# One DRAM row per token and choice for the FFN results of a four-layer chain, in place of three accumulators

## The chip, the cores and the metric

One Trainium2 chip, one core. The metric is the device time of one launch in microseconds, the median of several runs. The profile and the trace come from one profiled launch; "the span" is the time from its first to its last recorded instruction.

## The reference

The input x has 4 batches of 512 tokens of 256 float32 numbers. Four residual layers follow each other: x += attn_a(LN(x)), x += ffn(LN(x)), x += attn_b(LN(x)), x += ffn(LN(x)). The change touches the two FFN layers and what stands next to them. The heart of an FFN:

```python
scores = softmax(xt @ Wg.T)                    # 16 experts in 4 groups
gidx   = top_k(group_max(scores), 2)           # 2 groups of 4
topi   = top_k(masked(scores, gidx), 4)        # 4 experts for each token
h = silu(einsum('td,eid->eti', xt, W1)) * einsum('td,eid->eti', xt, W3)
expert_out = einsum('eti,edi->etd', h, W2)     # inner width 176
y = einsum('etd,te->td', expert_out, combine)  # weights of the 4 choices
z = silu(xt @ Ws1.T) * (xt @ Ws3.T) @ Ws2.T    # shared expert, width 352
return y + z
```

Each of the 2048 tokens has four choices, so there are 8192 rows of results in each FFN, and the output of a token is x + z + the sum of its four weighted rows.

## The kernel before

The two FFNs are called f (after attention a) and h (after attention b). Tokens lie in 16 tiles of 128 (four to a batch). All engines are programmed by hand with semaphores; SyncE (SP) issues the plain DMAs in the order of its program, GpSimd (POOL) the indirect ones.

**Attention a** runs as 32 slots (4 batches by 8 groups). For every slot n up to 23, SP (`sp_attn`, L434 to L446) waits until slot n's scores are done and loads the operands of slot n+8 with eight DMAs (`sp_stacks`, L388 and L397). After slots 2, 6, 10, ... it also moves the row maxima of half a batch, tile `mT`, to where TensorE reads them (`sp_move_maxima`, L379, two DMAs); the first scores of a later slot (PE L1682) need them. Behind the operands SP zeroes DRAM: a spare part of `x_slots` once (L440) and the accumulators of both FFNs (L445, 22 DMAs of 512 KB, one per slot).

**An FFN** sorts its tokens by expert. POOL scatters each token's row (256 numbers of LN(x) with the slot ids, weights and the token number) to `x_slots` in DRAM, sorted by expert: 64 indirect DMAs L685 (16 tiles by 4 choices, two in flight on semaphores `scat0` and `scat1`). SP loads the sorted rows in 72 tiles of 128 rows (`sp_ffn_slots`, L468, L470, L471) into 8 row buffers; eight of the tiles are mixed, 64 rows each of two experts. The first load waits for 40 scatters, the 25th for all 64. TensorE works on tiles in pairs: transposes (L1967), first layer (L1992), second layer (L2025, L2028). DVE weighs a tile's result into one of 8 buffers (L1476, tile `xnT`), after it has worked out with six to nine operations (`where`) which DRAM row each result goes to.

POOL then adds the result to one of three accumulators in DRAM with an accumulating indirect DMA (L701):

```python
if s >= ACCS:                      # the accumulator's last scatter has landed
    pool.wait_ge(sm(f"store{i % XR}"), ...)
pool.indirect_dma_start(y_acc[f][s % ACCS], dest[...], yt[...], compute_op=ALU.add)
```

There are 80 of them in each FFN, since a mixed tile needs two: each accumulator holds one row per token, and a scatter must not meet the same token twice. The first accumulator is filled with x + z beforehand (`store_x`, L489, four DMAs of 512 KB, three before the first tile load and one before the fifth). Before them SP puts empty rows behind each expert's region (L498, 16 DMAs from DRAM to DRAM of 64 rows). POOL issues 52 of the 64 scatters of x, then one result and two scatters of x in turn, then the other results.

**At the end of an FFN** SP waits for all results and loads the three accumulators of each batch (`sp_ffn_back`, L534, twelve DMAs of 512 KB). After f, the sum `back` + `back2` is DVE's for the first batch (L1237) and POOL's for the other three (L646, one operation for each token tile); DVE adds it to x (L1241) and takes the statistics for the next LayerNorm. After h DVE does all of it, and SP stores the output in four DMAs.

Of the kernel before, what the change touches and what calls it, by code (L numbers as in the profile page):

```python
# [23 lines left out]
P = 128  # L24
# [52 lines left out]
LATE_FIRST = 12  # L77
# [23 lines left out]
def build(nc, ins, out):  # L101
    ctx = ExitStack()
    with ctx:
# [28 lines left out]
        xm = xg[:, :, E:E + 2 * TOPK].rearrange("p q (a k) -> p q a k", a=2)  # L132
        x_row = xg[:, :, E + 2 * TOPK]
# [42 lines left out]
        c_f = sb("c_f", [P, 128 + 16 + 256 + NP + 2 * MIXED + 16 + XR + NT + 6])  # L176
# [9 lines left out]
        back = arena[:, o_p:o_p + NT * E].rearrange("p (t e) -> p t e", t=NT)  # L186
        back2 = arena[:, o_p + NT * E:o_p + 2 * NT * E].rearrange("p (t e) -> p t e", t=NT)
# [23 lines left out]
        dest = sb("dest", [P, NP], I32)  # L211
        where_k = sb("where_k", [P, 4, TOPK])
        where_n = sb("where_n", [P, 2, 4])
        slot_id = sb("slot_id", [P, NJ])
        slot_w = sb("slot_w", [P, NJ])
        first_row = sb("first_row", [P, NP], I32)
        pad_row = sb("pad_row", [P, NE], I32)
# [9 lines left out]
        y_acc = {f: [nc.dram_tensor(f"y_{f}{a}", (ROWS + 4 * P, E), F32).ap() for a in range(ACCS)] for f in "fh"}  # L227
# [18 lines left out]
        nowhere = c_f[:, o:o + XR]  # L246
        rows_i = c_f[:, o + XR:o + XR + NT]
        o += XR + NT
# [78 lines left out]
        def loads(q):  # L327


            return row_loads(q, NJ) + (2 if q % 2 == 0 else 1)  # L330
# [82 lines left out]
        def sp_attn(sp, s):  # L413
# [20 lines left out]
            for n in range(SLOT_N - G):  # L434
# [28 lines left out]
        def sp_ffn_slots(sp, f):  # L463
# [23 lines left out]
            def store_x(b):  # L487
                sp.wait_ge(sm("e_z_free"), TB * (b + 1) + past(f, NT))
# [11 lines left out]
            for b in range(B - 1):  # L500
                store_x(b)
# [3 lines left out]
            for j in range(NJ):  # L505
                if j == 4:
                    store_x(B - 1)
# [1634 lines left out]
```

## Time and profile before

| what | us |
|---|---|
| median of 3 runs (lowest to highest) | 1337.76 (1335.95 to 1340.88) |
| the profiled launch: device time | 1341.73 |
| the profiled launch: span | 1340.0 |
| attention a: slots | 112 to 316 |
| seam (output projection, gate) | 316 to 388 |
| FFN f, first scatter to last result | 388 to 659 |
| way back to attention b | 659 to 692 |
| attention b and its seam | 692 to 1043 |
| FFN h | 1043 to 1313 |
| last sums and stores | 1313 to 1340 |

Over the span TensorE is busy 1145.8 us (86%), DVE 874.6 (65%), POOL 689.8 (51%) and ScalarE 542.2 (40%). The mean granted TensorE clock is 0.934 of the full 2.4 GHz. The profiled launch is 3.97 us above the median of the runs, and its device time 1.73 us longer than its span. Bounds of stages are rounded to whole microseconds.

How to read the rows below: in a timeline a row has the start, the time taken, the engine, the line of the kernel, the operation, the tile written and the tile read, and in brackets the idle time of that engine before it with what ended it. "SPq" and "POOLq" are the sequencers. The chain of waits is the work that ended last, followed back from the end; a row "DMA a<-b" in it is time in which the chain waited for that transfer.

### The profile page before, as it was taken

Reading aid. Unit: us, or ns where it says so; the run is one execution under the profiler, and the core shown is the slowest. Engines: PE = TensorE matmul, PEld = TensorE weight load, DVE = VectorE, ACT = ScalarE, POOL = GpSimd, SP = SyncE. Lnnn points to the kernel's source line nnn. Section 1 sums busy time; section 2 is a strip of 40 time slices with the busy share of each in tenths; the row PEclk is TensorE's granted clock in tenths of the full one; section 3 lists DMA queues with packets and bytes.
Section 4 is the critical chain, followed back from the end, with each engine's and each line's share of the span. In section 5 each row is a group of like instructions: output and inputs, shape, how many; then the busy total and the mean of one; then the engine's idle time right before and its main releaser. Section 6 shows DMA issues by size and latency. Waiting matters only on the chain.

```text
span 1340.0 us, 26055 instructions
## 1 busy us (share of the span) xinstructions
PE 1145.8 (86%) x8706; PEld 614.8 (46%) x8706; DVE 874.6 (65%) x2067; ACT 542.2 (40%) x846; POOL 689.8 (51%) x841
## 2 busy tenths in 40 slices
PE   6888999998899699999368799999878996999990
PEld 2343443442655366565244344444337553666650
DVE  5688898882585245555388799999757732555543
ACT  2124777779431122222022377777864111222210
POOL 4352344444025567777463345554540556877771
PEclk9897999999889799999788899999998997999995
DMA  4424333320825478987654422222026256898868
GB/s 142 148 87 127 111 118 113 114 70 3 279 78 147 140 176 159 161 159 131 143 172 153 149 57 59 54 61 53 15 111 182 80 148 172 181 156 158 157 87 262
DMA packets 145875, 169.84 MB, mean 127 GB/s; under 512 B 20240, under 2 KB 130768, under 8 KB 145232
## 3 DMA queue, kind: packets, MB, share of 16 engines
q1 hardware_dynamic: 115856, 128.79, 33.4%
q0 software_dynamic: 29184, 38.36, 16.9%
q8 instruction: 73, 1.20, 0.4%
q10 hardware_dynamic: 704, 1.02, 0.2%
q14 instruction: 58, 0.48, 0.1%
HBM read 93.29 MB, written 76.18 MB: 126 GB/s over the span
## 4 chain that ended last, share of the span: by engine, by line
PE 56%; DVE 17%; DMA 12%; ACT 6%; issue 5%; SPq 3%; POOL 2%; POOLq 0%; ACTq 0%; DVEq 0%
PE pair_ps L1992 11%; PE o_ps L1757 9%; DMA x_slots<-y_sb,slot_i 8%; ACT arena L845 4%; DVE nm L1119 4%; PE pair_ps L2025 4%; DVE bm L1119 3%; PE pair_ps L2028 3%; PE t_ps L1783 2%; PE pair_ps L1707 2%; PE pair_ps L1588 2%; PE pair_ps L1999 2%; PE pair_ps L1687 2%; PE pair_ps L1712 2%; PE pair_ps L1682 2%
## 5 line engine op out<-in xcount | busy, mean ns | idle before, releaser
L845 ACT ACTIVATE arena<-pair_ps 128x1024 f32<-128x1024 f32 x320 | 322.9, 1024 | 130.7 <-PE pair_ps L1682 75.7
L625 POOL TENSOR_SCALAR_AFFINE_SELECT arena<-arena 128x512 f32<-128x512 f32 (+1 forms) x320 | 175.0, 547 | 241.3 <-ACT arena L845 240.8
L1119 DVE TENSOR_REDUCE nm<-pair_ps 128x2 f32<-128x1024 f32 (+1 forms) x192 | 232.8, 1222 | 34.0 <-PE pair_ps L1731 30.0
L685 POOL DMA_INDIRECT x_slots<-y_sb,slot_i x128 | 124.6, 973 | 171.4 <-DVE slot_i L1317 94.3
L1757 PE MATMUL o_ps<-arena 128*9 128x512 f32 (+7 forms) x2048 | 177.1, 441 | 4.2 <-POOL arena L625 4.1
L1992 PE MATMUL pair_ps<-arena 128*128 x512 | 169.9, 474 | 2.0 <-ACT arena L896 2.0
L1119 DVE TENSOR_REDUCE bm<-pair_ps 128x8 f32<-128x1024 f32 x128 | 155.3, 1217 | 4.5 <-PE pair_ps L1731 1.0
L701 POOL DMA_INDIRECT y_f<-xnT,dest x80 | 124.6, 1558 | 42.6 <-issue 20.9
L701 POOL DMA_INDIRECT y_h<-xnT,dest x80 | 125.3, 1567 | 40.3 <-issue 22.9
L1459 DVE TENSOR_TENSOR arena<-arena,pair_ps 128x128 f32<-128x128 f32 x144 | 41.5, 288 | 122.0 <-ACT arena L901 122.0
L1992 PEld LDWEIGHTS pair_ps<-arena 128*128 128x128 f32 x512 | 94.9, 197 | 44.0 <-issue 7.0
L901 ACT ACTIVATE arena<-pair_ps 128x176 f32<-128x176 f32 x144 | 45.7, 317 | 146.4 <-PE pair_ps L1992 130.0
L1476 DVE TENSOR_SCALAR xnT<-pair_ps,slot_w 128x256 f32<-128x256 f32 x144 | 64.7, 480 | 42.9 <-PE pair_ps L2030 25.8
L1934 PE MATMUL pair_ps<-arena 128*128 128x512 f32 (+1 forms) x192 | 91.7, 623 | 0.0
L1731 PE MATMUL pair_ps<-c_b 64*128 64x128 bf16 (+1 forms) x1280 | 85.4, 211 | 0.0
L1731 PEld LDWEIGHTS pair_ps<-c_b 64*128 64x128 bf16 x1280 | 61.0, 98 | 33.3 <-issue 4.2
L1707 PE MATMUL pair_ps<-arena 48*128 48x512 bf16 x256 | 51.2, 394 | 22.5 <-ACT arena L845 18.4
L1682 PE MATMUL pair_ps<-arena 51*128 51x512 bf16 x256 | 51.3, 396 | 15.3 <-DVE bm L1119 7.3
L1757 PEld LDWEIGHTS o_ps<-arena 128*9 128x9 f32 (+1 forms) x2048 | 39.1, 93 | 53.2 <-issue 30.7
L2025 PE MATMUL pair_ps<-arena 128*128 x224 | 59.2, 387 | 0.0
L896 ACT ACTIVATE arena<-t_ps 128x512 f32<-128x512 f32 x36 | 21.5, 597 | 92.4 <-PE t_ps L1967 92.4
L892 ACT ACTIVATE sil<-pair_ps 128x512 f32<-128x512 f32 (+1 forms) x24 | 14.3, 596 | 104.8 <-PE pair_ps L1934 100.2
(275 smaller groups left out, 2011.5 us busy)
## 6 DMA issues: line engine op xcount, KB each, us to landing
arena<-x_slots SPq DMA_DIRECT2D x128, 132.5 KB, 3.5
arena<-in_w SPq DMA_DIRECT2D x4, 2816.0 KB, 19.0
arena<-q_a SPq DMA_DIRECT2D x64, 96.0 KB
arena<-q_b SPq DMA_DIRECT2D x64, 96.0 KB
y_f<-hw SPq DMA_DIRECT2D x11, 512.0 KB, 2.9
y_h<-hw SPq DMA_DIRECT2D x11, 512.0 KB, 2.9
arena<-in_w SPq DMA_DIRECT2D x2, 2048.0 KB, 17.1
arena<-y_f SPq DMA_DIRECT2D x8, 512.0 KB, 8.9
```

The costliest lines, as they stand in the source:

```text
L625: pool.affine_select(p, p, pattern, ALU.is_ge, 0.0, base=0, channel_multiplier=-1)\
L685: pool.indirect_dma_start(x_slots, bass.IndirectOffsetOnAxis(ap=slot_i[:, t, k:k + 1], axis=0), y_sb[:, t, :], None).then_inc(sm(f"scat{n ...
L701: pool.indirect_dma_start(y_acc[f][s % ACCS], bass.IndirectOffsetOnAxis(ap=dest[:, to:to + 1], axis=0), yt[:, j % XR, :], None, compute_op ...
L845: act.activation(p_ring[:, U % RING, :], pair_ps[:, pair_at("T", n, u)].rearrange("p a c -> p (a c)"), ACT.Exp, scale=SCALE).then_inc(sm(" ...
L1119: dve.tensor_reduce(dst, src, X, ALU.max, negate=not 2 <= u < 4).then_inc(sm("t_max_done"), 1)
L1682: mm = pe.matmul(ps, k_of(s, g, h, KM, 0, P), q_of(g, h, KM, 0, T), start=True, stop=True, skip_group_check=True)
L1707: pe.matmul(ps, q_of(g, h, KQ, 3 * P, T), k_of(s, g, h, KQ, 0, T), start=True, stop=False, skip_group_check=True)
L1731: mm = pe.matmul(blocks[:, :, 64 * half:64 * half + 64], mask_h[lo:lo + 64, half * P:half * P + P], ident_b[lo:lo + 64, lo:lo + 64].unsque ...
L1757: mm = pe.matmul(o_ps[32 * h:32 * h + vw, T - c:T], v_all[:, g, TB * b + j, v0:v0 + vw], p_ring[:, U % RING, a:a + c], start=j == 0, stop= ...
L1934: mm = pe.matmul(st_ps[0:m, k % 2, 512 * a:512 * a + 512], ws13[:, a, e, r:r + m], xnT_all[:, e, b * T:(b + 1) * T], start=e == 0, stop=e ...
L1992: mm = pe.matmul(s_ps[:, j % 2, 0:2 * INTER], xgT[:, j // 2 % 2, j % 2, c, :], w13[:, c, ds(e, 1), :].rearrange("p a i -> p (a i)"), start ...
L2025: pe.matmul(st_ps[:, h, 512:512 + E], hsT[:, h, :], w2[:, 0, ds(e, 1), :].rearrange("p a d -> p (a d)"), start=True, stop=False, skip_grou ...
```

## The change

The results of an FFN no longer meet in DRAM. Each FFN gets a tensor `y_rows` with one row for each token and choice (8192 rows, and 1024 spare rows for empty slots). A result goes by a plain indirect DMA to its own row, so it waits for no other result, and a mixed tile needs one scatter instead of two: 72 in each FFN. The row carries its destinations along (268 numbers instead of 265), so `where` needs four operations. The sum over choices is made at the end: all four rows of a token are loaded (4 KB in one piece), halves are added, then quarters, then x, which stays in SBUF.

So `store_x`, the accumulators' zeroes and the empty rows behind each region (L498) are gone. In their place the whole of `x_slots` is zeroed during attention a: 65 DMAs of 549 KB, three in each slot up to 16 and two in slots 17 to 23, where there was one of 512 KB. All 64 scatters of x stand ahead of the first result. At the end 8.4 MB are loaded in each FFN instead of 6.3 MB: after f in four DMAs of 2 MB, after h in eight of 1 MB. The load of the last batch waits until x of the first batch is summed, whose buffer it takes. After f DVE sums the first batch; for the others POOL adds the halves, one operation of 2048 elements for each batch. After h DVE does it by pairs of token tiles, and SP stores the output in eight DMAs.

```diff
-REGION = ROWS + HALF
+REGION = ROWS
-EW = E + 2 * TOPK + 1
-ACCS = 3
+EW = E + 3 * TOPK
+Y_ROWS = ROWS * TOPK + P * XR
@@ sp_attn
-                if s == "a" and n == 0:
-                    sp.dma_start(x_slots[EMPTY:EMPTY + 4 * P, :].rearrange("(a p) e -> p a e", p=P),
+                for i in range(n, SLOT_ROWS // (4 * P) if s == "a" else 0, SLOT_N - G):
+                    sp.dma_start(x_slots[i * 4 * P:(i + 1) * 4 * P, :].rearrange("(a p) e -> p a e", p=P),
                                  zero.unsqueeze(1).to_broadcast([P, 4, EW])).then_inc(sm("cleared"), 16)
-                if s == "a" and n < 22:
-                    f, a = "fh"[n % 2], 0 if n < 2 else 1 if n < 12 else 2
-                    first = ROWS if n < 2 else (n // 2 - 1) % 5 * 4 * P
-                    sp.dma_start(y_acc[f][a][first:first + 4 * P, :].rearrange("(a p) e -> p a e", p=P),
-                                 zero[:, 0:E].unsqueeze(1).to_broadcast([P, 4, E])).then_inc(sm("cleared"), 16)
@@ sp_ffn_slots
-            sp.wait_ge(sm("e_pads"), 1 + past(f, 1))
-            for e in range(NE):
-                row = sp.value_load(pad_row[0:1, e:e + 1], min_val=0, max_val=EMPTY - HALF)
-                sp.dma_start(x_slots[ds(row, HALF), :], x_slots[EMPTY:EMPTY + HALF, :]).then_inc(sm("padded"), 16)
             sp.wait_ge(sm("e_order"), 1 + past(f, 1))
-            for b in range(B - 1):
-                store_x(b)
-            sp.wait_ge(sm("padded"), 16 * NE * (1 + past(f, 1)))
...
             for j in range(NJ):
-                if j == 4:
-                    store_x(B - 1)
@@ sp_ffn_back
+            rows = y_rows[f][0:ROWS * TOPK, :].rearrange("(t p k) e -> p t k e", p=P, k=TOPK)
             for b in range(B):
-                for a, to in ((0, x_sb), (1, back), (2, back2)):
-                    rows = y_acc[f][a][b * T:(b + 1) * T, :].rearrange("(t p) e -> p t e", p=P)
-                    sp.dma_start(to[:, b * TB:(b + 1) * TB, :], rows).then_inc(sm(f"load{2 * b + a % 2}"), 16)
+                if b == B - 1:
+                    sp.wait_ge(sm(f + "_x"), TB)
+                if f == "f":
+                    sp.dma_start(back[b], rows[:, b * TB:(b + 1) * TB]).then_inc(sm(f"load{2 * b}"), 16)
+                else:
+                    for u in (0, 2):
+                        sp.dma_start(back[b][:, u:u + 2], rows[:, b * TB + u:b * TB + u + 2])\
+                            .then_inc(sm(f"load{2 * b + u // 2}"), 16)
@@ pool_back
-            for t in range(TB, NT):
...
-                pool.tensor_tensor(back[:, t, :], back[:, t, :], back2[:, t, :], ALU.add).then_inc(sm("back_sum"), 1)
+            for b in range(1, B):
+                pool.wait_ge(sm(f"load{2 * b}"), 16 * loads(2 * b))
+                pool.tensor_tensor(back[b][:, :, 0:2, :], back[b][:, :, 0:2, :], back[b][:, :, 2:4, :], ALU.add)\
+                    .then_inc(sm("back_pool"), 1)
@@ pool_ffn
-                scatter_out(outs.index((j, 0)))
-                if j in MIX:
-                    scatter_out(outs.index((j, 1)))
+                pool.indirect_dma_start(y_rows[f], bass.IndirectOffsetOnAxis(ap=dest[:, j:j + 1], axis=0),
+                                        yt[:, j % XR, :], None).then_inc(sm(f"store{j % XR}"), 16)
...
-            for n in range(TH * TOPK, EARLY_T * TOPK + LATE_FIRST):
+            for n in range(TH * TOPK, NT * TOPK):
                 scatter(n)
-            late = range(EARLY_T * TOPK + LATE_FIRST, NT * TOPK)
             for j in range(NJ):
                 result_out(j)
-                for n in late[2 * j:2 * j + 2]:
-                    scatter(n)
@@ dve_sum, dve_last
+        def dve_sum(dve, f, b, u, n):
+            t, part = TB * b + u, back[b][:, u:u + n]
+            dve.tensor_tensor(part[:, :, 0, :], part[:, :, 0, :], part[:, :, 1, :], ALU.add).then_inc(sm("back_sum"), n)
...
+            dve.tensor_tensor(x_sb[:, t:t + n, :], x_sb[:, t:t + n, :], part[:, :, 0, :], ALU.add).then_inc(sm(f + "_x"), n)
```

In attention a, on SP, this stood behind slot 2 before (`arena<-q_a` and `arena<-k_a` are the operands of a later slot, `hw` is the tile of zeroes, `mT` the row maxima):

```order
L388 DMA arena<-q_a 48x1024
L397 DMA arena<-k_a 24x512
L397 DMA arena<-k_a 16x512
L397 DMA arena<-k_a 8x512
L445 DMA y_f<-hw 128x4x256
L379 DMA arena<-mT 3x8x512 x2
L388 DMA arena<-q_a 48x1024
```

And now, at the same place:

```order
L385 DMA arena<-q_a 48x1024
L394 DMA arena<-k_a 24x512
L394 DMA arena<-k_a 16x512
L394 DMA arena<-k_a 8x512
L437 DMA x_slots<-hw 128x4x268 x3
L376 DMA arena<-mT 3x8x512 x2
L385 DMA arena<-q_a 48x1024
```

Three zeroing transfers stand ahead of the maxima on SP's queue, where one stood. On POOL, FFN f read as follows before (`AFFINE_SELECT` is attention's mask, `xnT` the weighed results, `dest` their rows):

```order
L625 AFFINE_SELECT arena<-arena 128x4x128
L685 DMA x_slots<-y_sb,slot_i 34304x265 x52
L701 DMA y_f<-xnT,dest 2560x256
L685 DMA x_slots<-y_sb,slot_i 34304x265 x2
L701 DMA y_f<-xnT,dest 2560x256
L685 DMA x_slots<-y_sb,slot_i 34304x265 x2
```

And now, with the way back behind it:

```order
L608 AFFINE_SELECT arena<-arena 128x4x128
L666 DMA x_slots<-y_sb,slot_i 33280x268 x64
L672 DMA y_f<-xnT,dest 9216x256 x72
L626 TENSOR_TENSOR arena<-arena 128x4x512
L626 TENSOR_TENSOR y_sb<-y_sb 128x4x512
L626 TENSOR_TENSOR arena<-arena 128x4x512
L695 MEMSET arena 128x256
L637 MEMSET arena 128x4096
```

The twelve late scatters of x moved ahead of the results, and the twelve additions of a token tile (L646 before) became three.

## Rows read from the trace of the kernel before

**Rows 1.** Windows by stage: busy time of each engine, PEclk, DMA share, GB/s.

```profile
112.00:316.00 204.00, 187.50 (x2394) 81.09 (x2394) 173.77 (x205) 150.07 (x167) 93.19 (x183) 0.98 0.35 106
...
659.00:692.00 33.00, 12.26 (x35) 7.40 (x36) 21.78 (x53) 4.64 (x16) 15.41 (x17) 0.66 0.60 191
```

**Rows 2.** Timeline of SP and PE behind slot 6 of attention a.

```profile
166.52 0.38 SPq L445 DMA_DIRECT2D y_f<-hw  x1
166.94 1.48 SPq L379 DMA_DIRECT2D arena<-mT  x2
...
171.39 0.39 PE L1682 MATMUL pair_ps<-arena 51*128 51x512 bf16 x2
```

**Rows 3.** Windows of half a microsecond at the same place (last two columns DMA).

```profile
167.50:168.00 0.50, 0.50 (x10) 0.21 (x8) 0.50 (x1) 0.50 (x2) 0.14 (x1) 1.00 1.09 344
...
168.50:169.00 0.50, 0.50 (x6) 0.33 (x7) 0.50 (x1) 0.50 (x1) 0.00 (x0) 1.00 0.96 318
169.00:169.50 0.50, 0.50 (x11) 0.24 (x12) 0.50 (x1) 0.32 (x2) 0.23 (x1) 1.00 0.26 84
```

**Rows 4.** Timeline of PE where slot 4 begins.

```profile
142.53 0.39 PE L1682 MATMUL pair_ps<-arena 51*128 51x512 bf16 x2 [0.71 <-DMA arena<-mT]
```

**Rows 5.** Timeline of POOL beside `store_x`, in f and in h.

```profile
436.15 0.96 POOL L685 DMA_INDIRECT x_slots<-y_sb,slot_i  x1 [2.91 <-DMA x_slots<-y_sb,slot_i]
...
445.25 0.96 POOL L685 DMA_INDIRECT x_slots<-y_sb,slot_i  x1 [2.31 <-DMA x_slots<-y_sb,slot_i]
...
1084.78 0.96 POOL L685 DMA_INDIRECT x_slots<-y_sb,slot_i  x1 [0.57 <-DMA x_slots<-y_sb,slot_i]
1087.74 0.96 POOL L685 DMA_INDIRECT x_slots<-y_sb,slot_i  x1 [2.00 <-DMA x_slots<-y_sb,slot_i]
...
1092.53 0.96 POOL L685 DMA_INDIRECT x_slots<-y_sb,slot_i  x1 [2.57 <-DMA x_slots<-y_sb,slot_i]
...
1098.28 0.96 POOL L685 DMA_INDIRECT x_slots<-y_sb,slot_i  x1 [2.04 <-DMA x_slots<-y_sb,slot_i]
```

**Rows 6.** Timeline of DVE and POOL at the last pair of tiles of f.

```profile
649.86 1.07 DVE L1476 TENSOR_SCALAR xnT<-pair_ps,slot_w 128x256 f32<-128x256 f32 x2 [2.08 <-PE pair_ps L2011]
...
655.08 1.55 POOL L701 DMA_INDIRECT y_f<-xnT,dest  x1 [0.30 <-issue]
```

**Rows 7.** The chain of waits at the end of f.

```profile
655.08 3.73 DMA y_f<-xnT,dest
```

**Rows 8.** The line view of the scatters of x (L685).

```profile
DMA to landing us min/median/max: 2.4/2.8/5.7
```

**Rows 9.** Timeline of DVE, POOL and PE on the way back from f.

```profile
666.57 0.43 DVE L1237 TENSOR_TENSOR arena<-arena 128x256 f32<-128x256 f32 x1 [15.64 <-DMA arena<-y_f]
...
671.42 2.99 POOL L646 TENSOR_TENSOR arena<-arena 128x256 f32<-128x256 f32 x4 [14.79 <-DVE arena L1237]
...
683.72 3.51 POOL L656 MEMSET arena<- 128x4096 f32 x1
...
684.57 2.68 DVE L952 TENSOR_SCALAR nw<-nw 128x4 f32<-128x4 f32 x1
...
689.52 5.15 PE L1610 MATMUL pair_ps<-xnT,wqkv 128*128 128x512 f32 x8 [4.27 <-DVE arena L999]
...
699.63 3.60 PE L1610 MATMUL pair_ps<-xnT,wqkv 128*128 128x512 f32 x8
```

**Rows 10.** The page's costliest groups: a DVE operation that reads 1024 elements.

```profile
L1119 DVE TENSOR_REDUCE bm<-pair_ps 128x8 f32<-128x1024 f32 x128 | 155.3, 1217 | 4.5 <-PE pair_ps L1731 1.0
```

**Rows 11.** Windows of the weight loads (large rows) and of the loads after f.

```profile
343.50:366.00 22.50, 19.96 (x100) 16.73 (x99) 14.41 (x50) 9.24 (x24) 0.00 (x0) 0.85 1.04 392
...
662.00:678.00 16.00, 2.53 (x8) 1.89 (x8) 10.47 (x29) 0.97 (x3) 5.35 (x8) 0.50 1.08 349
```

**Rows 12.** The chain of waits at the end of the kernel.

```profile
1308.90 3.68 DMA y_h<-xnT,dest
...
1324.54 8.81 DMA arena<-y_h
```

More of the change, by code:

```diff
@@ L185, in build @@
         y_flat = y_sb[:, :, :].rearrange("p t e -> p (t e)")
-        back = arena[:, o_p:o_p + NT * E].rearrange("p (t e) -> p t e", t=NT)
-        back2 = arena[:, o_p + NT * E:o_p + 2 * NT * E].rearrange("p (t e) -> p t e", t=NT)
+        back = [part.rearrange("p (u k e) -> p u k e", u=TB, k=TOPK) for part in
+                (arena[:, o_p:o_p + T * 8], arena[:, o_p + T * 8:o_p + T * 16], y_flat[:, 0:T * 8], arena[:, o_p:o_p + T * 8])]
         sil = sb("sil", [P, 2, T])
@@ L226, in build @@
         k_d = {s: nc.dram_tensor("k_" + s, (B, BLOCKS[s] - 2, 3, P, T), BF16).ap() for s in "ab"}
-        y_acc = {f: [nc.dram_tensor(f"y_{f}{a}", (ROWS + 4 * P, E), F32).ap() for a in range(ACCS)] for f in "fh"}
+        y_rows = {f: nc.dram_tensor(f"y_{f}", (Y_ROWS, E), F32).ap() for f in "fh"}
         pair_ps = ctx.enter_context(nc.psum_tensor("pair_ps", [P, RINGP, 2, 512], F32))
@@ L558, in _ @@
             sp_ffn_back(sp, "h")
-            for b in range(B):
-                sp.wait_ge(sm("h_x"), (b + 1) * TB)
-                sp.dma_start(out_d[:, b * TB:(b + 1) * TB, :], x_sb[:, b * TB:(b + 1) * TB, :]).then_inc(sm("stored"), 16)
-            sp.wait_ge(sm("stored"), 16 * B)
+            for t in range(0, NT, 2):
+                sp.wait_ge(sm("h_x"), t + 2)
+                sp.dma_start(out_d[:, t:t + 2, :], x_sb[:, t:t + 2, :]).then_inc(sm("stored"), 16)
+            sp.wait_ge(sm("stored"), 16 * NT // 2)
         def pool_rotated(pool, b):
@@ L1077, in dve_prologue @@
                 for u in range(TB):
-                    dve_back(dve, "f", u)
+                    dve_back(dve, u)
                 dve_rstd(dve, 5, 2, 0, TB)
@@ new lines, in dve_back @@
+        def dve_back(dve, t):
+            b = t // TB
+            if t % TB == 0:
+                if b == 0:
+                    dve.wait_ge(sm("load0"), 16 * loads(0))
+                    dve.tensor_tensor(back[0][:, :, 0:2, :], back[0][:, :, 0:2, :], back[0][:, :, 2:4, :], ALU.add)\
+                        .then_inc(sm("back_half"), 1)
+                    dve.wait_ge(sm("back_half"), 1)
+                else:
+                    dve.wait_ge(sm("back_pool"), b)
+                dve_sum(dve, "f", b, 0, TB)
+                dve.wait_ge(sm("f_x"), TB * (b + 1))
+            dve_stats(dve, 2, t)
@@ new lines, in dve_last @@
+        def dve_last(dve):
+            for b in range(B):
+                for u in (0, 2):
+                    q = 2 * b + u // 2
+                    dve.wait_ge(sm(f"load{q}"), 16 * (loads(q) + row_loads(q, NJ) + 1))
+                    part = back[b][:, u:u + 2]
+                    dve.tensor_tensor(part[:, :, 0:2, :], part[:, :, 0:2, :], part[:, :, 2:4, :], ALU.add)\
+                        .then_inc(sm("back_half"), 1)
+                    dve.wait_ge(sm("back_half"), q + 2)
+                    dve_sum(dve, "h", b, u, 2)
@@ L1537, in _ @@
             dve_ffn(dve, "h")
-            for t in range(NT):
-                dve_back(dve, "h", t)
+            dve_last(dve)
         def pe_turn(pe, s, b, u):
```

102 lines of the change are left out of this document (24 added, 78 removed).

## The prediction, made before the changed kernel was timed

> **What bounds the kernel now.** I read the windows by stage first, to see what limits each stage that the change enters, then the chain of waits for which piece ends last there, and then the timelines of the engines in those pieces. Four places matter, and they have different limits. In attention a TensorE is busy 187.5 of 204 us while the DMA engines are used at 0.35 [rows 1]: bytes are free there unless something that TensorE needs stands in line behind them. At the head of an FFN the chain goes through POOL's scatters of x, two in flight, so any transfer that slows a scatter shows in the end. In the middle of an FFN it goes through TensorE's pairs of tiles; nothing of the change lies there. At both ends (the way back to attention b and the last sums) TensorE stands still or nearly so: 12.26 us busy in 33, granted clock 0.66 [rows 1]. There the loads and DVE are the path, and every added byte counts.
>
> **The zeroes in attention a.** Before, one transfer of 524 KB (512 rows of 1 KB) follows each slot's operands; now three of 549 KB up to slot 16, two from slot 17 on. All are on SP's queue, and behind slots 2, 6, 10, 14, 18 and 22 the row maxima stand behind them. Behind slot 6 the zeroes were issued at 166.52 and the maxima at 166.94 [rows 2]. The zeroes' data flow from 167.5 to 169.0 at 318 to 344 GB/s, and only then does the rate fall to 84, the trickle of the maxima's small rows [rows 3]: they waited for the zeroes to drain. TensorE asked for them at 171.39 without a wait [rows 2]; behind slot 2 it did wait, 0.71 us [rows 4]. I take the slack behind slot 6 as 0.6 us, an estimate: the trickle ends after 169.5, and about a microsecond passes until it is signalled.
> Three zeroes are 1.65 MB, 1.12 MB more than one: at 344 GB/s that is 3.3 us. Behind slot 2 all of it is lost (3.3); behind 6, 10 and 14 3.3 - 0.6 = 2.7 each (8.1); behind 18, with two in place of one, 0.57 MB or 1.7 us, less 0.6 (1.1); behind 22 two in place of none, 1.10 MB or 3.2 us, against the slack 0.6 and the 1.5 us that a zero transfer took elsewhere, so 1.1. Sum **+13.6 us**. The operands of a slot are loaded eight slots ahead, so I give their lateness nothing; without that lead each slot would wait. Bounds: 0, if the maxima are not held up by the transfers ahead, and +23, if TensorE's clock falls at the four long waits and slots regain nothing (below).
>
> **The heads of the FFNs.** Gone are three `store_x` ahead of the first load. POOL's idle time beside them is 2.91 and 2.31 us in f, and 2.00, 2.57 and 2.04 in h, where a scatter otherwise waits some 0.57 [rows 5]: (5.22 - 1.14) + (6.61 - 1.71) = 4.1 + 4.9 = 9.0 us. The fourth `store_x` stands before the fifth tile load; its 512 KB take 1.5 us at 349 GB/s [rows 11], of which I take 1 us in each FFN. Sum **-11**, bounds -6 (the scatters' own completion takes the place of part of it) and -15 (the 16 transfers of empty rows, also gone, slowed scatters too). Without `store_x` the loads are no longer behind anything that SP must issue.
> All 64 scatters of x now precede the first result. The next twelve cost about 1.5 us each as the others do, so POOL is free for results some 18 us after the 52nd, when about seven results lie in the eight buffers. I give that nothing: each later result takes 0.96 + 0.30 us of POOL [rows 5, 6] instead of 1.55 + 0.30, while a tile comes every 2.4 us, so it catches up. Bounds 0 and +3 for each FFN, if the eighth buffer is full first. `where` shrinks off the path: DVE waits for TensorE there [rows 6].
>
> **The ends of the FFNs.** In f the last pair's results are ready by about 650.4 and 650.9 [rows 6]. Three accumulating scatters of 1.55 us followed, the last issued at 655.08 [rows 6]; it landed 3.73 later, at 658.8 [rows 7]. Now two plain ones of 0.96 us [rows 5] follow with 0.30 between, and a plain scatter lands a median 2.8 us after its issue [rows 8]: 650.5 + 1.3 + 2.8 = 654.6. That is -4.2; h ends with the same mixed tile, so **-8.4** for both, bounds -7 and -9.
>
> **The way back to attention b.** The first sum of DVE came at 666.57 [rows 9], 7.8 us after the last landing. It waited for 1.57 MB at 349 GB/s (4.5 us), the rest (3.3) being fixed. Now it waits for 2.10 MB in rows of 4 KB, which I price like the weights' large rows at 392 GB/s [rows 11]: 5.35 us, so +0.9. DVE then adds 2048, 1024 and 1024 elements. At the rate of its operation on 1024 (1.22 us, [rows 10]) that is 4.9 us, in place of eight additions of 256 at 0.43 [rows 9], 3.4: +1.5. So the LayerNorm of batch 0 starts 2.4 us later.
> POOL now adds 2048 elements in one operation. Four of 256 took it 2.99 us [rows 9], so one takes up to 6.0, and I estimate 4.4, since longer operations have less start-up to carry. While POOL ran its memset of 3.51 us from 683.72, a DVE operation on four elements took 2.68 us, until that memset ended [rows 9]. So DVE's small steps between sums and LayerNorm can stand behind POOL for up to 4.4 us, once for batch 0 and again for batch 1. I take 3.6 us for both together, half of each wait less what the loads give back: **+6**, bounds +2 (the waits fall beside TensorE) and +12.
>
> **The tail.** The last load landed at 1333.35 [rows 12]; 6.29 MB took 20.8 us from the last result's landing at 1312.58, in the same rows. At 392 GB/s 8.39 MB take 21.4 + 3.3 = 24.7, so +3.9. Behind it DVE has two token tiles left instead of four: 2.4 us by the rate of [rows 10] instead of 3.3, and a store of half the size (-0.3). Sum **+3**, and +5.5 if these rows run at 349.
> The page "DMA: Bandwidth & Descriptors" of the Trainium skill (section "iDMA fabric — 4 AXI ports for 8 engines, asymmetric across TPBs", a load stream alone) has 408.7 GB/s for loads of HBM with rows of 4 KiB; by it the tail would be +2.1 and the way back +5.8. No run here yet has such rows, and the sum goes by 392.
>
> **Sum:** +13.6 - 11 - 8.4 + 6 + 3 = +3.2 us. Made against the profiled launch (1341.73), that is 1345; against the median, which lies 3.97 lower, **1341 us**. A measurement of this kernel tells about 0.5% (6.7 us) from no change, so the forecast is no change: large terms of both signs that nearly cancel. Its own range is 1332 to 1344.
>
> **Rivals.**
> A. *The zeroes hold up nothing.* Then the first term is 0, and 1341 - 13.6 = 1327. For it: the DMA share of that stage is 0.35, and only one wait of 0.71 us shows today. Against it: rows 3, where the maxima's data come after the zeroes'. Or half of it is hidden (+6.8), the heads give -15 and the way back costs +2: 6.8 - 15 - 8.4 + 2 + 3 = -11.6, so 1326. Faster, both together 0.25.
> B. *TensorE's clock falls at the new waits.* On the way back PE idled 4.27 us, and the eight matmuls after it took 5.15 us where the same eight later took 3.60 [rows 9]; the stage's granted clock is 0.66, between 1.2 and 2.4 GHz [rows 1]. It decides if the clock falls at the waits of about 3 us in attention a as it did here: four times 1.55 is +6.2, so 1347. Against it: TensorE is busy on either side of each wait. Slower, 0.18.
> C. *POOL's long additions stop DVE.* Each of DVE's additions and small steps on the way back waits for a whole POOL operation: two full ones of 4.4 us on the path, with 2.4 from above +11, and the time is 1341 + 5 = 1346, or 1349 at 6.0 us for an addition. It decides where POOL starts an addition just ahead of DVE's step; the memset row speaks for it. Slower, 0.15.
> The rule behind C is in the Trainium skill, "SBUF — State Buffer", section "SBUF: two separate sides": DVE and GpSimd share a port pair as an exclusive lock held for a whole instruction, and the loser blocks fully. It speaks against one long POOL operation in place of four short ones.
> D. *The change reorders without saving*: accumulating scatters were hidden by TensorE but for the last, and the scatters of x still go two at a time, so only the ends (-8.4) pay, with 0 at the heads for 9 of the 11 us: 1350. Against it: rows 5. Inside the slower part.
>
> **Numbers.** No change (1331 to 1344.5): 0.42. Faster: 0.25 (A). Slower: 0.33 (B 0.18, C 0.15, D within them). The range 1327 to 1354 reaches from A, with one in ten left below, to B and C together (1341 + 6.2 + 5 = 1352) and the bound of the tail (+2.5).
>
> **What would show it.** Right: in attention a PE's scores (L1682) wait for `mT` at six places, 1 to 3.5 us each, some 13 us in all; POOL's gaps at the heads gone, and the first tile load about 4 to 5 us sooner after the first scatter; the first load of the way back 4.2 us sooner after the last result; first sum 0.9 us later after that; a last load about 25 us after the last landing. Wrong: no wait for `mT` (A), a granted clock that falls in attention a (B), DVE's small steps of 3 us and more beside L626 on POOL (C), or results waiting for free buffers in the first ten tiles.

## The result: 2% slower, and the profile after

The changed kernel took 1364.65 us (median; 1360.19 to 1366.79) against 1336.62 us for the kernel before in the same comparison: ratio 1.0202, 95% interval 1.0181 to 1.0222. The forecast was 1341 with a range to 1354. The profiled launch of the changed kernel has a span of 1362.6 us, 22.6 more than that of the kernel before. The medians are 28.0 us apart: the profiled launch of the kernel before lies 5.1 us above its median in this comparison, that of the changed kernel at its median.

Four events cut both spans into the same five stretches: the first scatter of x in f, the first load of the way back, the first scatter of x in h, and the first load of the tail. They stand in the timelines of POOL and SP:

| stretch | before | after | change | predicted |
|---|---|---|---|---|
| start to first scatter of f | 388.66 | 408.28 | +19.6 | +13.6 |
| FFN f | 270.23 | 262.57 | -7.7 | -9.7 |
| way back and attention b | 385.04 | 399.12 | +14.1 | +6 |
| FFN h | 268.74 | 262.89 | -5.9 | -9.7 |
| tail (to the span's end) | 27.33 | 29.74 | +2.4 | +3 |
| sum | 1340.0 | 1362.6 | +22.6 | +3.2 |

One trace tells such a stretch only to some microseconds. Among the traces of this document, those in which the code of a stretch is that of the changed kernel gave 408.28 to 413.89 us for the first stretch (ten traces), 257.94 to 262.80 and 262.41 to 266.17 for the two FFNs (eight) and 396.60 to 399.34 for the way back (five). The kernel before has one trace.

**Attention a.** One timeline of SP and one of PE behind slot 6, as [rows 2] before:

```profile
173.11 2.70 SPq L437 DMA_DIRECT2D x_slots<-hw  x3
175.86 2.52 SPq L376 DMA_DIRECT2D arena<-mT  x2
```

```profile
181.49 0.61 PE L1644 MATMUL pair_ps<-arena 51*128 51x512 bf16 x2 [4.33 <-DMA arena<-mT]
...
215.73 0.39 PE L1644 MATMUL pair_ps<-arena 51*128 51x512 bf16 x2 [3.38 <-DMA arena<-mT]
...
217.79 0.61 PE L1644 MATMUL pair_ps<-arena 51*128 51x512 bf16 x2
```

The zeroes of this slot took SP 2.70 us to issue where one took 0.38, and the two DMAs of the maxima 2.52 instead of 1.48. In windows of a microsecond (busy time of PE, PEld, DVE, ACT and POOL, then PEclk, DMA share, GB/s) the zeroes' data fill the DMA engines until 179, and the maxima and the next operands follow at a lower rate, as in [rows 3]; the last line, of two microseconds, stands behind the wait of 3.38 us:

```profile
177.00:178.00 1.00, 0.16 (x6) 0.00 (x0) 0.81 (x2) 0.89 (x1) 0.04 (x1) 1.00 1.05 353
178.00:179.00 1.00, 0.00 (x0) 0.00 (x0) 0.43 (x1) 0.00 (x0) 0.59 (x1) 1.00 1.08 347
179.00:180.00 1.00, 0.00 (x0) 0.00 (x0) 0.00 (x0) 0.00 (x0) 0.00 (x0) 0.61 0.98 191
180.00:181.00 1.00, 0.00 (x0) 0.00 (x0) 0.00 (x0) 0.00 (x0) 0.00 (x0) 0.50 0.55 138
181.00:182.00 1.00, 0.51 (x4) 0.31 (x6) 0.00 (x0) 0.00 (x0) 0.00 (x0) 0.50 0.45 140
...
217.00:219.00 2.00, 2.00 (x24) 0.75 (x20) 0.70 (x2) 0.75 (x2) 0.41 (x1) 0.50 0.84 282
```

TensorE stands for 4.33 us, and its granted clock falls to 0.50 (1.2 GHz) before the maxima are there: the two score matmuls took 0.61 us. After the wait of 3.38 they took 0.39, but two microseconds later the clock was at 0.50 there too, and the next two took 0.61. The clock fell in this way in or just behind five of the six waits, all but that of 1.61 us. From the first scores behind a wait to the next transposes (L1745) TensorE needed 6.12, 5.58, 4.91, 4.86 and 5.03 us at those five and 3.58 at the sixth, 8.6 us more in all. The six waits of the stage are 4.62, 4.33, 3.38, 3.53, 1.61 and 1.99 us, 19.5 in all, at the six places that the prediction named; one of 0.71 stood there before [rows 4]. From the first slot to the first scatter of f, before and now:

```profile
111.98:388.66 276.68, 249.47 (x2836) 120.26 (x2837) 209.13 (x350) 193.02 (x243) 104.70 (x205) 0.96 0.38 117
```

```profile
111.94:408.28 296.34, 253.09 (x2839) 119.85 (x2840) 209.20 (x351) 194.85 (x244) 104.86 (x204) 0.94 0.61 189
```

TensorE is idle 16.0 us longer (43.3 instead of 27.2) and busy 3.6 us longer.

**The heads.** POOL's scatters of x now follow each other in 1.46 us on average up to the 40th (1.63 before), and DVE weighs the first result of f 77.9 us after the first scatter (87.9 before). But then POOL, DVE and PE read:

```profile
506.78 0.96 POOL L666 DMA_INDIRECT x_slots<-y_sb,slot_i  x1 [1.78 <-DMA x_slots<-y_sb,slot_i]
508.05 0.96 POOL L672 DMA_INDIRECT y_f<-xnT,dest  x1 [0.31 <-issue]
```

```profile
486.18 0.88 DVE L1450 TENSOR_SCALAR xnT<-pair_ps,slot_w 128x256 f32<-128x256 f32 x2 [0.69 <-PE pair_ps L1992]
...
500.85 0.88 DVE L1450 TENSOR_SCALAR xnT<-pair_ps,slot_w 128x256 f32<-128x256 f32 x2 [0.55 <-PE pair_ps L1992]
510.70 0.48 DVE L1450 TENSOR_SCALAR xnT<-pair_ps,slot_w 128x256 f32<-128x256 f32 x1 [5.76 <-DMA y_f<-xnT,dest]
```

```profile
513.08 1.46 PE L1987 MATMUL pair_ps<-arena 128*128 x4 [4.19 <-DVE arena L1443]
```

Eight results were ready by 501.7; the first left at 508.05, after the last scatter of x. DVE had no buffer for the ninth and stood 5.76 us, PE behind it 4.19. In the kernel before the ninth and tenth results waited for TensorE alone:

```profile
495.64 0.88 DVE L1476 TENSOR_SCALAR xnT<-pair_ps,slot_w 128x256 f32<-128x256 f32 x2 [0.69 <-PE pair_ps L2030]
```

In the eight traces with this FFN code DVE's wait for the first free buffer is 2.64 to 5.88 us in f and 5.84 to 7.66 in h. From the first result to the last pair the expert part of f takes 179.7 us instead of 173.3, that of h 180.4 instead of 174.1.

**The ends.** The chain of waits shows what [rows 7] showed with 3.73, and the wait for the first load behind it:

```profile
667.11 0.96 POOL y_f L672
668.07 0.30 issue
668.37 2.39 DMA y_f<-xnT,dest
...
670.85 7.63 DMA arena<-y_f
```

From DVE's last pair (665.87) to the first load it is 5.0 us in place of 9.0, in h as well: -8.1 for both.

**The way back.** The timeline that answers to [rows 9]:

```profile
678.50 2.29 DVE L1204 TENSOR_TENSOR arena<-arena 128x2048 f32<-128x2048 f32 x1 [11.56 <-DMA arena<-y_f]
...
683.67 4.50 POOL L626 TENSOR_TENSOR arena<-arena 128x2048 f32<-128x2048 f32 x1 [14.35 <-DMA arena<-y_f]
...
685.75 2.45 DVE L905 TENSOR_SCALAR nw<-mv 128x4 f32<-128x4 f32 x1
...
688.78 4.49 POOL L626 TENSOR_TENSOR y_sb<-y_sb 128x2048 f32<-128x2048 f32 x1 [0.61 <-DMA y_sb<-y_f]
688.88 4.42 DVE L909 TENSOR_TENSOR nw<-nw 128x4 f32<-128x4 f32 x1
...
693.73 9.32 DVE L934 TENSOR_SCALAR xn<-x_sb,mv,rstd 128x256 f32<-128x256 f32 x4
693.87 4.62 POOL L626 TENSOR_TENSOR arena<-arena 128x2048 f32<-128x2048 f32 x1 [0.60 <-DMA arena<-y_f]
```

A DVE operation on four elements (L909) starts 0.10 us behind POOL's second addition and ends with it. The four LayerNorm operations of batch 0 need 1.38 us when nothing is in the way (shown below); here they take 9.32, one of them behind the third addition and one behind a memset. In the kernel before these four took 1.79 us:

```profile
674.87 1.79 DVE L976 TENSOR_SCALAR xn<-x_sb,mv,rstd 128x256 f32<-128x256 f32 x4
```

So the LayerNorm of batch 0 ends 32.2 us after the first load instead of 17.8, and TensorE's first transposes come 23.4 us after it instead of 16.5. The first sum came 7.65 us after that load, 7.68 before: a third more bytes cost nothing here.

**The tail.** The windows of its loads, in rows of 4 KB (before: 349 after f, [rows 11]); the last line is the tail:

```profile
672.00:678.00 6.00, 0.00 (x0) 0.00 (x0) 0.00 (x0) 0.00 (x0) 0.00 (x0) 0.50 0.96 362
678.00:690.00 12.00, 0.00 (x0) 0.00 (x0) 10.75 (x15) 0.20 (x1) 5.72 (x2) 0.50 1.02 411
...
1336.00:1356.00 20.00, 0.00 (x0) 0.00 (x0) 16.87 (x20) 0.00 (x0) 0.00 (x0) 0.50 1.03 410
```

DVE is busy 16.87 of 20 us in the tail, and from the first sum at 1337.78 on the chain of waits goes through DVE, not through the loads as in [rows 12].

### The profile page after: what moved, and what is told of

It is laid out like the page before. It is cut to its first block, busy times and chain, and to the rows that moved or that the text cites. A ratio compares the mean times of both kernels' runs of the same rounds, so it can differ in the third digit from the quotient of the medians.

```text
span 1362.6 us, 25746 instructions
## 1 busy us (share of the span) xinstructions
PE 1156.4 (85%) x8706; PEld 618.0 (45%) x8706; DVE 878.0 (64%) x1941; ACT 543.8 (40%) x846; POOL 583.5 (43%) x816
## 4 chain that ended last, share of the span: by engine, by line
PE 50%; DVE 18%; DMA 16%; issue 6%; ACT 5%; SPq 3%; POOL 2%; DVEq 0%; POOLq 0%; ACTq 0%
DMA x_slots<-y_sb,slot_i 12%; PE pair_ps L1954 9%; PE o_ps L1719 8%; DVE nm L1077 4%; ACT arena L803 4%; PE pair_ps L1987 3%; DVE bm L1077 3%; PE pair_ps L1990 2%; PE t_ps L1745 2%; PE pair_ps L1669 2%; DMA arena<-mT 2%; PE pair_ps L1644 2%; PE pair_ps L1550 2%; PE pair_ps L1649 2%; PE pair_ps L1941 2%
## 5 line engine op out<-in xcount | busy, mean ns | idle before, releaser
L1719 PE MATMUL o_ps<-arena 128*9 128x512 f32 (+7 forms) x2048 | 181.9, 451 | 4.5 <-POOL arena L608 4.3
L672 POOL DMA_INDIRECT y_h<-xnT,dest x72 | 69.0, 959 | 93.4 <-DVE xnT L1450 76.1
L672 POOL DMA_INDIRECT y_f<-xnT,dest x72 | 69.1, 959 | 92.5 <-DVE xnT L1450 79.2
L1719 PEld LDWEIGHTS o_ps<-arena 128*9 128x9 f32 (+1 forms) x2048 | 39.3, 93 | 55.1 <-issue 32.2
## 6 DMA issues: line engine op xcount, KB each, us to landing
arena<-in_w SPq DMA_DIRECT2D x4, 2816.0 KB, 18.1
```

What stands on the lines that cost most here:

```text
L672: pool.indirect_dma_start(y_rows[f], bass.IndirectOffsetOnAxis(ap=dest[:, j:j + 1], axis=0), yt[:, j % XR, :], None).then_inc(sm(f"store{j ...
L1719: mm = pe.matmul(o_ps[32 * h:32 * h + vw, T - c:T], v_all[:, g, TB * b + j, v0:v0 + vw], p_ring[:, U % RING, a:a + c], start=j == 0, stop= ...
```

## The experiments

The theory after this reading: three losses, each in a stretch of its own. The zeroes stand ahead of the maxima on the queue (some 19 us), POOL is late for the first results (some 6 in each FFN), and POOL's long additions stop DVE (the most of 14). The rivals are that more bytes slow their stage wherever they stand, that the waits only use slack, and that the loss of the way back is DVE's work or the loads. Stretches are those of the table.

**The last twelve scatters back between the results.**

```diff
-            for n in range(TH * TOPK, NT * TOPK):
+            for n in range(TH * TOPK, NT * TOPK - 12):
                 scatter(n)
+            late = range(NT * TOPK - 12, NT * TOPK)
             for j in range(NJ):
                 result_out(j)
+                for n in late[2 * j:2 * j + 2]:
+                    scatter(n)
```

> The changed kernel (median 1364.65) with the last twelve scatters of x put back between the first results, two behind each. Theory: in the changed kernel POOL is free for results so late that DVE's ninth result waits for a free buffer (idle 5.76 us in f, 6.39 in h) and TensorE behind it (4.19 us); without it each FFN ends 4 to 5 us sooner, so 1355 to 1357, and no idle of DVE that ends with a landing of a result. Rival: the wait only uses slack, or twelve scatters beside the results slow the tile loads as much: 1362 to 1367, with the wait gone.

1354.91 us, ratio 1.0124 (1.0083 to 1.0166): the lower end of the theory's 1355 to 1357. FFN f took 255.6 us (262.6), h 257.1 (262.9), below all eight traces without this edit, and DVE no longer waits for a landing; the fifth pair of results follows the fourth after a pair's time:

```profile
504.95 0.88 DVE L1453 TENSOR_SCALAR xnT<-pair_ps,slot_w 128x256 f32<-128x256 f32 x2 [0.55 <-PE pair_ps L1995]
509.73 0.88 DVE L1453 TENSOR_SCALAR xnT<-pair_ps,slot_w 128x256 f32<-128x256 f32 x2 [0.69 <-PE pair_ps L1995]
```

**The maxima ahead of the zeroes.**

```diff
             for n in range(SLOT_N - G):
-                if n % 4 == 3:
-                    sp_move_maxima(sp, s, (n + 1) // 4)
                 sp.wait_ge(sm("t_st_done"), 5 * n + 5 + ahead(s, UNITS * SLOT_N))
                 sp_stacks(sp, s, n + G, f"in{n % 2}")
+                if n % 4 == 2:
+                    sp_move_maxima(sp, s, (n + 2) // 4)
                 for i in range(n, SLOT_ROWS // (4 * P) if s == "a" else 0, SLOT_N - G):
```

> The changed kernel with the move of the row maxima issued ahead of the zeroes of the same slot instead of behind them; the same bytes, the same DMAs. Theory: TensorE's six waits for the maxima (4.62, 4.33, 3.38, 3.53, 1.61 and 1.99 us, 19.5 together) come from the place in the queue, so nearly all go: 1345 to 1348. Rival: the zeroes' bytes slow every other transfer in attention a wherever they stand, and the waits shrink by less than half: 1355 to 1365.

1348.78 us, ratio 1.0090 (1.0062 to 1.0117), a little above the expected 1345 to 1348. The first scatter of f came at 390.72 (408.28; 388.66 before). The zeroes are the same 35.7 MB, and the DMA engines are used at 0.75 from 112 to 316 us (0.72 in the changed kernel). TensorE waits for the maxima at four places, 0.38, 0.61, 0.95 and 2.12 us:

```profile
168.72 1.48 SPq L376 DMA_DIRECT2D arena<-mT  x2
170.25 2.08 SPq L437 DMA_DIRECT2D x_slots<-hw  x3
```

```profile
172.19 0.39 PE L1644 MATMUL pair_ps<-arena 51*128 51x512 bf16 x2 [0.61 <-DMA arena<-mT]
...
233.56 0.61 PE L1644 MATMUL pair_ps<-arena 51*128 51x512 bf16 x2 [2.12 <-DMA arena<-mT]
```

It was the place in the queue: 17.6 of the stage's 19.6 us. The page "DMA: Bandwidth & Descriptors" of the Trainium skill (section "Queues, rings and completion order") has each engine take a ring's descriptors in the order of the ring, and this pair of runs agrees. The first scatter of f came at 390.02 to 392.59 us in the three traces with the maxima first and at 408.28 to 413.89 in the ten without. The bytes are not quite free all the same: the clock fell at the wait of 2.12 us, and TensorE waited 4.8 us in all for operands (`k_a`), for which it did not wait in the changed kernel.

**The first additions of batches 1 to 3 on DVE.** 
```diff
@@ pool_back
                 pool.wait_ge(sm(f"load{2 * b}"), 16 * loads(2 * b))
-                pool.tensor_tensor(back[b][:, :, 0:2, :], back[b][:, :, 0:2, :], back[b][:, :, 2:4, :], ALU.add)\
...
@@ dve_back
-                if b == 0:
-                    dve.wait_ge(sm("load0"), 16 * loads(0))
-                    dve.tensor_tensor(back[0][:, :, 0:2, :], back[0][:, :, 0:2, :], back[0][:, :, 2:4, :], ALU.add)\
...
-                else:
-                    dve.wait_ge(sm("back_pool"), b)
+                dve.wait_ge(sm(f"load{2 * b}"), 16 * loads(2 * b))
+                dve.tensor_tensor(back[b][:, :, 0:2, :], back[b][:, :, 0:2, :], back[b][:, :, 2:4, :], ALU.add)\
...
```

> The changed kernel with the first additions of batches 1 to 3 on the way back made by DVE instead of POOL (POOL only waits for the loads). Theory: DVE's small steps of batch 0 wait for POOL's long operations (2.45, 4.42 and 9.32 us for what takes 0.2 to 1.8), so the first transposes of attention b come some 12 us sooner after the last result (now 26), and DVE pays 2.3 us for each of three batches: 1352 to 1358. Rival: DVE's additional work takes the place of the waits, or the loads are the bound: 1361 to 1368.

1368.26 us, ratio 1.0244 (1.0210 to 1.0278): the rival's case, at its upper end. The first transposes came 17.0 us after the first load (23.4), so the waits for POOL were real; yet the whole stretch was 395.6 us, only 3.5 less. Three additions of 2.3 us now stand in DVE's queue ahead of steps for which POOL and TensorE wait; that they took the gain back is my reading, which no run tried apart.

**POOL's additions in four pieces.**

```diff
-                pool.tensor_tensor(back[b][:, :, 0:2, :], back[b][:, :, 0:2, :], back[b][:, :, 2:4, :], ALU.add)\
...
+                for u in range(TB):
+                    pool.tensor_tensor(back[b][:, u, 0:2, :], back[b][:, u, 0:2, :], back[b][:, u, 2:4, :], ALU.add)\
...
-                    dve.wait_ge(sm("back_pool"), b)
+                    dve.wait_ge(sm("back_pool"), TB * b)
```

> The changed kernel with each POOL addition of 2048 elements on the way back cut into four of 512 (1.26 us each by an operation of that size elsewhere). If the length of one operation is what DVE waits for, the waits fall to 1.3 us each and the time to 1354 to 1358. If it is POOL's total work, that is 15 us instead of 13.6 and DVE is let in once after each operation, so that with some eight small steps in the way the gain is 3 to 6 us: 1358 to 1362. If neither, 1364.

1359.72 us, ratio 1.0170 (1.0135 to 1.0206); the stretch fell to 392.2 us. That is the middle case: DVE's steps wait 1.2 us instead of 4.4, but more of them do:

```profile
690.61 1.19 DVE L910 TENSOR_TENSOR nw<-nw 128x4 f32<-128x4 f32 x1
691.83 0.17 DVE L911 TENSOR_SCALAR nw<-nw 128x4 f32<-128x4 f32 x1
692.03 1.22 DVE L912 TENSOR_TENSOR rstd<-nw 128x4 f32<-128x4 f32 x1
693.28 5.18 DVE L935 TENSOR_SCALAR xn<-x_sb,mv,rstd 128x256 f32<-128x256 f32 x4
```

By the whole time its interval overlaps that of the changed kernel.

**Token tile by token tile on both engines.** POOL as in the run before; DVE:

```diff
...
-                dve_sum(dve, "f", b, 0, TB)
-                dve.wait_ge(sm("f_x"), TB * (b + 1))
...
+            dve_sum(dve, "f", b, u, 1)
+            dve.wait_ge(sm("f_x"), t + 1)
             dve_stats(dve, 2, t)
```

> The changed kernel with the additions of the way back made token tile by token tile on both engines, as the kernel before had them: POOL four operations of 512 elements for each of batches 1 to 3, DVE one of 512 (batch 0), 256 and 256 with the statistics between them. Theory: what is left after short POOL operations (first load of the way back to first scatter of h 392.2 us, against 399.1 in the changed kernel and 385.0 before) is DVE's whole-batch operations of 1.2 to 2.3 us, which stand ahead of the rotation's steps for which POOL and TensorE wait: 386 to 389 us for that stretch, 1351 to 1355 in all. Rival: what is left is the work itself (512 instead of 256 elements for each tile on POOL, a third more bytes): 391 to 393 us, 1357 to 1361 in all.

1360.06 us, ratio 1.0204 (1.0176 to 1.0232): the rival's whole time and no gain that the time can tell; the stretch, 396.4 us, is neither theory's. My second theory, that DVE's whole-batch operations are what is left, fell. DVE now makes twelve additions for batch 0 instead of three, the last of them beside POOL and 1.37 us long where 0.42 was enough, and the first transposes came 25.3 us after the first load.

**All three together.** The edits of the first, the second and the last run above in one kernel.

> The changed kernel with all three: the last twelve scatters of x between the results, the row maxima ahead of the zeroes, and the additions of the way back by token tiles. If the three losses are separate, the gains add up: 10 and 16 from the first two runs and 11 of the third's expectation, from 1364.65 to 1326 to 1330, faster than the kernel before by 0.4 to 0.8%. If they cover each other, or the kernel before is bound by something that none touches: 1333 to 1340.

1331.13 us, ratio 0.9984 (0.9971 to 0.9997) against 1333.88 in its comparison. The losses of attention a and of the FFNs add up (first scatter of f at 390.02, f 255.1 us, h 257.6); the way back kept 396.9 us, and the time is 1.1 us above the expected 1326 to 1330.

**Spare stores of x, and spare empty rows.** Two runs put back, without use for the output, the four stores of x (first run) and 16 transfers of 64 rows besides (second run):

```diff
...
+            for b in range(B - 1):
+                store_x(b)
             for parity in range(2):
...
             for j in range(NJ):
+                if j == 4:
+                    store_x(B - 1)
@@ second run
+            sp.wait_ge(sm("scat0"), 16 * (7 + past(f, NT * TOPK // 2)))
+            for e in range(NE):
+                sp.dma_start(spare_p[f][e * HALF:(e + 1) * HALF, :], x_slots[EMPTY:EMPTY + HALF, :]).then_inc(sm("padded"), 16)
...
```

> The changed kernel with four transfers of 512 KB from x to spare DRAM rows in each FFN put back, at the places and behind the waits that store_x had; nobody needs their data before the way back. Theory of the prediction: they, and not the 16 transfers of empty rows, slow the heads, so the time from the first scatter of x to TensorE's first tile (71.1 us before, 63.0 in the changed kernel, in f) comes to 67 to 69. Rival: the empty rows or the scatters' own order made the difference: 63 to 64.

> The run with spare stores of x again, and besides them 16 transfers of 64 rows from DRAM to spare DRAM in each FFN, at about the place that the empty rows had, awaited before the first tile load. With the stores alone the first tile came 65.2 us after the first scatter in f and 66.4 in h, against 63.0 and 63.8 without, and 71.1 and 70.5 in the kernel before. If the empty rows are the other half of the gain: 69 to 72. If not (the number of scatters' bytes, the zeroed accumulators, the order): 65 to 67.

TensorE's first tile came 65.2 us (f) and 66.4 (h) after the first scatter with the stores, 68.0 and 69.4 with the empty rows besides; 63.0 and 63.8 in the changed kernel, 71.1 and 70.5 before. So the stores cost 2.2 and 2.6 us, the empty rows 2.9 and 3.0, and 3.1 and 1.1 stay unexplained. Each kernel was timed once, and the numbers are from its trace. In the eleven traces with the heads of the changed kernel this time lies between 62.3 and 64.4 us in f and between 62.3 and 65.5 in h, so each of these differences is good to one or two microseconds only.

**POOL waits for DVE's LayerNorm.** 
```diff
                 pool.wait_ge(sm(f"load{2 * b}"), 16 * loads(2 * b))
+                pool.wait_ge(sm("b_xn"), TB * b)
```

> The changed kernel in which POOL starts the additions of a batch on the way back only when the LayerNorm of the batch before is done, as the kernel before let it start only when batch 0 was summed; the additions keep their 2048 elements. If DVE's waits for POOL on the first LayerNorm are the loss, the first transposes of attention b come 17 us after the first load as in the kernel before (23.4 in the changed kernel), and the stretch from that load to the first scatter of h is 388 to 392 us (399.1 in the changed kernel, 385.0 before); in all 1354 to 1358. If the loss is the work that DVE and POOL have in common (three additions of 4.5 us that nothing else may overlap), the wait moves to batch 1 and the stretch is 395 to 399 us.

1380.12 us, ratio 1.0316 (1.0284 to 1.0349): worse than either expectation. The first transposes came at 17.0 us, but the stretch grew to 411.4. Now DVE waits for POOL openly:

```profile
689.34 4.51 POOL L627 TENSOR_TENSOR arena<-arena 128x2048 f32<-128x2048 f32 x1 [19.50 <-DVE xn L935]
```

```profile
693.96 1.23 DVE L1194 TENSOR_TENSOR arena<-arena 128x1024 f32<-128x1024 f32 x1 [4.28 <-POOL arena L627]
```

**Without POOL's additions; without DVE's first one too.** 
```diff
@@ both
-                pool.tensor_tensor(back[b][:, :, 0:2, :], back[b][:, :, 0:2, :], back[b][:, :, 2:4, :], ALU.add)\
...
-                    dve.wait_ge(sm("back_pool"), b)
+                    dve.wait_ge(sm(f"load{2 * b}"), 16 * loads(2 * b))
@@ second run
-                    dve.tensor_tensor(back[0][:, :, 0:2, :], back[0][:, :, 0:2, :], back[0][:, :, 2:4, :], ALU.add)\
...
```

> The changed kernel with POOL's three additions on the way back from f left out, so that batches 1 to 3 sum two of their four rows; all loads, DVE's operations and the batches' order stay. If POOL's additions (their length in the chain and the waits of DVE for them) are the loss of the way back, the stretch from its first load to the first scatter of h falls from 399.1 to 386 to 389 us (385.0 in the kernel before). If DVE's whole-batch operations or the larger loads are a part, it stays at 391 us or more.

> The run without POOL's additions, with DVE's first addition of batch 0 (2048 elements, 2.3 us) left out as well, so that every batch sums two of its four rows after f. What is left of the loss is then the loads and DVE's operations on 1024 elements. If DVE's additional addition is on the path, the stretch is 2.3 us shorter than in the run before this; if the loads set the pace, the same.

1352.98 and 1352.92 us (each timed once, and with rows left out of the sums, so the output is not that of the reference); the stretch is 383.0 us in the first, below the 385.0 of the kernel before, and 385.3 in the second. In the first the LayerNorm of batch 0 runs without a stop and ends 17.9 us after the first load:

```profile
691.80 0.16 DVE L907 TENSOR_TENSOR nw<-nw 128x4 f32<-128x4 f32 x1
...
692.41 1.38 DVE L932 TENSOR_SCALAR xn<-x_sb,mv,rstd 128x256 f32<-128x256 f32 x4
```

So POOL's additions are the whole loss of the way back, as far as single traces tell: 399.1 - 383.0 = 16 us for 13.6 us of POOL's time, where 14.1 were lost. The larger loads, DVE's whole-batch operations and its first addition of batch 0 cost nothing that the stretch tells; without that addition the first transposes came 14.6 us after the first load instead of 17.1, and the gain was not kept. Not shown is how the loss divides between DVE's stopped steps and the longer additions that batches 1 to 3 wait for: in the two runs where batch 0 was no longer stopped but the additions stayed (on DVE, and behind POOL's wait) its LayerNorm ended 17.8 us after the first load, and other waits took the place of the stops.

**The first two edits with POOL's pieces.** Late scatters, maxima first, POOL's additions in pieces of 512 and DVE's by batches: the edits of the first, the second and the fourth run in one kernel.

> The changed kernel with the last twelve scatters of x between the results, the row maxima ahead of the zeroes, and POOL's additions of the way back in pieces of 512 elements (DVE's by whole batches, unlike the run with all three before it). The stretch from the first load of the way back to the first scatter of h was 392.2 us with these pieces, 396.9 in that run: so 1331.1 less 3 to 5, 1326 to 1328, faster than the kernel before by 0.4 to 0.6%. If that difference was chance: 1330 to 1332.

1331.50 us against 1336.93: ratio 0.9956 (0.9941 to 0.9970), 0.44% faster than the kernel before. The ratio is the expected one, but the time is that of the other case, 1330 to 1332, in which the 392.2 us of the way back were chance: the same code gave 395.0 here. The kernel with all three edits took 1331.13 us; that the two ratios differ comes from the kernel before, which took 1333.88 in that comparison and 1336.93 in this one. Which of the two is faster is not shown.

## Why the prediction was wrong

- **The zeroes** (+13.6, measured +19.6). The mechanism, the six places and the rule of the queue were right; the term was mis-sized, and the clock, which the sum put at nothing, fell. The waits alone came to 18.8 us more than before (19.5 - 0.7). The working counted bytes alone; three zeroes also took 2.0 to 2.7 us to issue instead of 0.4, and the maxima's DMAs a microsecond more. Rival B named the clock and priced it at 6.2 us for four waits; it fell at five of six, with 8.6 us of slower matmuls behind them. The argument against B, that TensorE is busy on either side of each wait, did not hold. Waits and clock do not add up to the stretch: TensorE's idle time grew by 16.0 us and its busy time by 3.6, so a part of both was regained elsewhere in the stage. How the excess of the waits divides between issue and data was not tried apart.
- **The heads** (-11). To the first result they gained 10.0 us in f and 8.1 in h, 18.1 together, more than the bound of -15. The working blamed `store_x` alone; by the spare transfers it is 2.2 to 2.6 us in each FFN, and the empty rows, which stood in the bound and not in the sum, 2.9 to 3.0.
- **The twelve scatters ahead of the results** ("I give that nothing", bounds 0 and +3 for each FFN). This step failed. Measured: the expert part grew by 6.4 and 6.3 us, and putting the twelve back gave 10 us. The 7 us that the heads gave beyond -11 hide half of this in the table, which is luck. The line took 1.5 us for a scatter where the last twelve, beside the tile loads, took 1.9 (22.6 us together), so POOL's first result left 23.8 us after the 52nd scatter and not 18; and the first result was ready 2.0 us after that scatter, sooner than in the kernel before (3.5). Nine results were due by then, and there are eight buffers. That POOL "catches up" later is true and does not help: the wait for the first buffer is paid once.
- **The ends** (-8.4, measured -8.1): as worked out.
- **The way back** (+6, measured +14.1). This step failed in size: the waits behind POOL were put at 3.6 us, and without POOL's additions the whole +14.1 is gone. Rival C had the mechanism and said +11. The loads cost nothing against an estimate of +0.9; the additions of batch 0, +1.5 in the sum, put off its LayerNorm by 1.3 us (7.25 us behind the first sum instead of 5.93), which the stretch does not show; "half of each wait" had no row behind it. The steps of 2.45, 4.42 and 9.32 us are stops in a row for batch 0 alone, not one for batch 0 and one for batch 1, since POOL's operations follow each other with gaps of 0.6 us, in which one to three small steps of DVE pass. The Trainium skill's page "SBUF — State Buffer", section "SBUF: two separate sides", says that the loser of the shared port pair blocks for the whole instruction; L909 above, 4.42 us under an addition of 4.49, agrees, and it was the rule that spoke against this change.
- **The tail** (+3, measured +2.4), for another reason than was given, so the near number is partly luck: the loads ran at 410 GB/s instead of the 392 taken, and DVE became the bound. The page "DMA: Bandwidth & Descriptors" of the Trainium skill has 408.7 (section "iDMA fabric — 4 AXI ports for 8 engines, asymmetric across TPBs"); the windows agree with it.

The sum missed by 19.4 us of span: +6.0 on the zeroes, +5.8 net on the FFNs, +8.1 on the way back and -0.6 on the tail, roundings apart; by the medians it missed by 23.7 (1341 against 1364.65). Three of the four signs of being wrong that the prediction named came: a clock that falls in attention a, long steps of DVE beside L626, and results that wait for a buffer among the first ten tiles.

## What to carry to other kernels

Before a transfer without hurry is put on a queue, look for the small one with a reader behind it: here, by one trace each, 35.7 MB of zeroes cost 19.6 us while the row maxima stood behind them, and 2.1 us once the maxima stood in front. When a change lets one engine's work precede another's, count the buffers between them with the new times of both sides. An addition that moves from small operations on POOL to long ones is priced by every DVE step that falls beside it, not by POOL's own idle time.

## What the runs showed that I had not expected

- Removing 13.6 us of POOL's additions took 16 us off the stretch, though POOL is idle for much of that stage. For batch 0 DVE was stopped by additions that it did not need the results of.
- Waiting openly was dearer than being blocked: with POOL started after each LayerNorm the stretch was 411.4 us, against 399.1 with the blocked steps.
- The loads of 4 KB rows ran at 411 GB/s where rows of 1 KB ran at 349, so 2.1 MB came in the time of 1.6: the first sum began 7.65 us after its first load and 7.68 before.
